# A vision tower's feed-forward attention: image-wise softmax, weights normalised by GpSimd, TensorE in row and column tiles

**Trace summary.** How to read it: one execution, slowest core, us unless ns; L and a number is a source line. 1 busy time by engine, 2 the same in 40 slices (tenths; PEclk the granted TensorE clock), 3 DMA queues, 4 the chain that set the end, 5 groups by cost and what they waited for, 6 DMA issues and landing times.

```text
span 1015.9 us, 19986 instructions
## 1 busy us (share of the span) xinstructions
PE 878.4 (86%) x6474; PEld 748.1 (74%) x6475; DVE 668.8 (66%) x2334; ACT 502.8 (49%) x1059; POOL 408.2 (40%) x495
## 2 busy tenths in 40 slices
PE   2489888999999999999999999999898888478881
PEld 1377777878887888878788887878787766468770
DVE  7255565595969687786969687775745555446662
ACT  1235455565565555565565556443343232068770
POOL 7011011132334435352524434252433444448995
PEclk9679899999999998999999999997675765579996
DMA  8675244133140404133140400000000140024434
GB/s 183 156 172 121 47 95 101 39 64 78 25 99 10 107 2 106 34 75 66 42 96 12 106 2 12 1 13 1 12 1 11 46 158 5 15 60 54 54 47 102
DMA packets 75762, 61.66 MB, mean 61 GB/s; under 512 B 8120, under 2 KB 72348, under 8 KB 75484
## 3 DMA queue, kind: packets, MB, share of 16 engines
q1 hardware_dynamic: 64684, 54.58, 23.1%
q0 software_dynamic: 7808, 4.83, 3.7%
q10 hardware_dynamic: 3184, 1.14, 0.6%
HBM read 51.45 MB, written 11.75 MB: 62 GB/s over the span
## 4 chain that ended last, share of the span: by engine, by line
PE 44%; issue 17%; POOL 16%; DVE 16%; SPq 3%; ACT 2%; DMA 1%; POOLq 0%; DVEq 0%; ACTq 0%
PE ps_t L898 8%; PE ps_a L942 4%; POOL rows_by_expert L856 4%; PE ps_e L929 4%; PE ps_s L909 3%; DVE x_ring L1402 3%; POOL rs_m L531 3%; PE ps_a L1056 3%; PE ps_a L1038 3%; PE ps_a L973 3%; POOL km L809 2%; POOL rs_f L801 2%; PE ps_e L918 2%; PE ps_f L966 2%; POOL h_rows L526 2%
## 5 line engine op out<-in xcount | busy, mean ns | idle before, releaser
L898 PE MATMUL ps_t<-xd,w_tok 124*128 124x256 f32 x672 | 210.0, 434 | 19.5 <-DVE xd L1575 19.5
L898 PEld LDWEIGHTS ps_t<-xd,w_tok 124*128 124x128 f32 x672 | 126.7, 203 | 44.3 <-issue 20.2
L1189 ACT ACTIVATE eT<-ps_e 65x260 f32<-65x260 f32 x128 | 49.1, 383 | 186.7 <-PE ps_e L918 185.1
L1189 ACT ACTIVATE xd<-arena 28x896 f32<-28x896 f32 x96 | 106.5, 1115 | 30.2 <-DMA arena<-in_x 28.4
L1530 DVE RECIPROCAL rcx<-ps_e 65x4 f32<-65x4 f32 x128 | 22.4, 175 | 140.9 <-PE ps_e L929 140.2
L809 POOL TENSOR_TENSOR km<-kT,head_mask 128x260 f32<-128x260 f32 x128 | 79.6, 631 | 81.7 <-PE ps_s L909 81.4
L801 POOL TENSOR_TENSOR rs_f<-ve_f,mhalf 65x4 f32<-65x4 f32 x32 | 38.5, 1203 | 172.5 <-DVE ve_f L1392 172.5
L918 PEld LDWEIGHTS ps_e<-ident,e 65*65 65x65 f32 x512 | 54.9, 160 | 59.8 <-issue 51.0
L929 PE MATMUL ps_e<-va,eT 65*65 65x17 f32 x1024 | 90.2, 223 | 7.8 <-ACT eT L1189 7.6
L909 PE MATMUL ps_s<-km,qT 128*65 128x260 f32 x256 | 94.7, 456 | 2.4 <-POOL km L809 1.3
L929 PEld LDWEIGHTS ps_e<-va,eT 65*65 65x65 f32 x1024 | 83.0, 157 | 16.2 <-ACT eT L1189 11.8
(11 more groups left out here) (244 smaller groups left out, 1989.1 us busy)
## 6 DMA issues: line engine op xcount, KB each, us to landing
arena<-in_x SPq DMA_DIRECT2D x192, 196.0 KB
osb<-rows_by_expert SPq DMA_DIRECT2D x40, 66.0 KB, 1.9
h_rows<-h SPq DMA_DIRECT2D x16, 130.0 KB
out<-h_rows SPq DMA_DIRECT2D x1, 2080.0 KB, 8.3
arena<-in_L_ffn_W SPq DMA_DIRECT2D x1, 2048.0 KB, 8.4
arena<-in_L_tok_W SPq DMA_DIRECT2D x1, 1176.0 KB, 5.7
h_rows<-hT_all SPq DMA_DIRECT2D x2, 512.0 KB
rows_by_expert<-ts,pos_i POOLq DMA_INDIRECT x64, 2.2
```

Of the source, the lines that this page charges most:

```text
L898: mm = nc.tensor.matmul(ps_t[:, 0:GI * NPP], w_tok[0:KP, s, :], xd[0:KP, :, s, :], start=(s == 0), stop=(s == STEPS - 1))
L1189: nc.scalar.activation(dst, src, ACT.Copy).then_inc(s, 1)
```

**Old kernel.**

| what | us |
|---|---|
| median of 3 runs | 1010.91 (1010.55 to 1011.89) |
| the profiled execution | 1017.64 |
| its span | 1015.9 |
| TensorE matmul busy in the span | 878.4 (86%) |
| VectorE busy | 668.8 (66%) |
| ScalarE busy | 502.8 (49%) |
| GpSimd busy | 408.2 (40%) |
| one full body, 486.8 to 533.6 | 46.8 |
| in it: TensorE, VectorE, ScalarE, GpSimd busy | 44.28, 36.96, 27.08, 19.80 |

**Task.**

```python
q = (x @ Wq + bq).reshape(B, S, NH, dh)            # B=64 images, S=65 tokens, NH=8 heads, dh=16
k = (x @ Wk + bk).reshape(B, S, NH, dh)
v = (x @ Wv + bv).reshape(B, S, NH, dh)
scores = jnp.einsum('bqhd,bkhd->bhqk', q, k) / jnp.sqrt(dh)
attn = jax.nn.softmax(scores, axis=-1)
ctx = jnp.einsum('bhqk,bkhd->bqhd', attn, v).reshape(B, S, D)
sa = ctx @ Wo + bo
x = _layernorm(x + sa, g1, beta1)                  # then 8 experts, each token to one of them
```

**Change tried.** F2 now treats one whole image in two slots. The scores of an image are two matmuls on the partitions 0 to 63 and 64 to 127, against four copies of k that ScalarE writes with a scale of one or zero for each feature. VectorE also sums the exponentials and takes the reciprocals; GpSimd multiplies the exponentials by them. The contexts come out transposed, on four strips of 32 output partitions, and ScalarE copies them to cxT. Scores, transposed weights and contexts share two banks. The ranks of the routing move from slot 3 and the score bank to slot 5 and another one. GpSimd's scatters come after the second half of the slice weights and the fourth image's weights.

```diff
-            def masked_k(g, u, p):
-                b, hf = u // 2, u % 2
-                upto(pool, s_s2p, UNITS, g, u - 1)
-                kv = kT[:, p, b * S:(b + 1) * S].unsqueeze(1).broadcast_to([D, UH, S])
-                mv = head_mask[:, hf * UH:(hf + 1) * UH].unsqueeze(2).broadcast_to([D, UH, S])
-                nc.gpsimd.tensor_tensor(km[:, u % 2, :, :], kv, mv, ALU.mult).then_inc(s_km, 1)
+            def attention_weights(g, b):
+                e = e2[:, b % 2, :, :].rearrange("p a n -> p (a n)").rearrange("p (h n) -> p h n", h=H)
+                upto(pool, s_er, GI, g, b + 1)
+                nc.gpsimd.tensor_tensor(e, e, sm2[:, b % 2, :].unsqueeze(2).broadcast_to([S, H, S]), ALU.mult).then_inc(s_en, 1)
...
-                masks(0, 1)
                 if F1:
                     rstd("f1", s_f1c, s_f1r, f1)
...
-                masks(2, 3)
                 if A1:
                     rstd("a1", s_a1c, s_a1r, g1)
-                masks(4)
+                if F2:
+                    attention_weights(f2, 0)
+                    attention_weights(f2, 1)
                 if F3:
                     rstd("f3", s_f3c, s_f3r, f3)
...
-                masks(6, 7)
+                if F2:
+                    attention_weights(f2, 2)
                 if A1:
                     weights(g1, 0)
+                    weights(g1, 1)
+                if F2:
+                    attention_weights(f2, 3)
                 if F4:
...
                     for b in range(GI):
                         pool.indirect_dma_start(xs_dram, bass.IndirectOffsetOnAxis(ap=pos_i[:, 1 - p, b:b + 1], axis=0),
                                                 ts[:, 1 - p, b, :], None).then_inc(s_scat[1 - p], 16)
-                if A1:
-                    weights(g1, 1)
...
-            def scores(g, u, pq):
...
-                nc.tensor.matmul(ps_s[0:S, 0:UW], qT[:, pq, b * S:(b + 1) * S],
-                                 km[:, u % 2, :, :].rearrange("p h s -> p (h s)"), start=True, stop=True)\
-                    .then_inc(s_s2p, 1)
+            def scores(g, b, pq):
...
+                upto(pe, s_s2, GI, g, b)
+                upto(pe, s_eT, GI, g, b - 1)
+                upto(pe, s_cT, GI, g, b - 1)
+                cols = slice(b * S, (b + 1) * S)
+                for t in range(2):
+                    rows = slice(64 * t, 64 * t + 64)
+                    mm = nc.tensor.matmul(ps_h[0:S, t * 512:t * 512 + SW].rearrange("p (r n) -> p r n", r=HR), qT[rows, pq, cols],
+                                          kT[rows, pq, :, cols], start=True, stop=True)
+                mm.then_inc(s_s2p, 1)
+
+            def weight_transposes(g, b):
+                upto(pe, s_en, GI, g, b + 1)
+                upto(pe, s_cT, GI, g, b)
+                upto(pe, s_s2, GI, g, b + 2 if b < GI - 1 or g < G - 1 else GI)
+                for h in range(H):
+                    c0 = (h // 4) * 512 + (h % 4) * S
+                    mm = nc.tensor.transpose(ps_h[0:S, c0:c0 + S], e2[:, b % 2, h // 4, (h % 4) * S:(h % 4 + 1) * S], ident[0:S, 0:S])
...
-                for h in range(UH):
-                    hd = hf * UH + h
-                    mm = nc.tensor.matmul(ps_e[0:S, c0 + h * VW:c0 + (h + 1) * VW], eT[:, u % 2, h * S:(h + 1) * S],
-                                          va[:, pq, b, hd * VW:(hd + 1) * VW], start=True, stop=True)
+                for r in range(HT):
+                    for t in range(4):
+                        h = HT * t + r
+                        mm = nc.tensor.matmul(ps_h[32 * t:32 * t + 32, CX0:CX0 + S],
+                                              va[:, pq, b * 4 + t, 2 * r:2 * r + 2, :].rearrange("p r n -> p (r n)"),
+                                              eT[:, h // 4, (h % 4) * S:(h % 4 + 1) * S], start=(r == 0), stop=(r == HT - 1))
...
-                            for b in range(GI):
-                                mm = nc.tensor.transpose(ps_f[:, b * S:(b + 1) * S], cx[:, p, b, :], ident[0:S, 0:S])
-                            mm.then_inc(s_cTp, 1)
...
+                            for r in range(HR):
+                                nc.scalar.activation(kT[:, p, r, :], ps_f[:, 0:R], ACT.Copy, scale=head_rows[:, r:r + 1]).then_inc(s_k, 1)
...
+                    if C_ and slot % 2 == 1:
+                        upto(act, s_cp, GI, gc_, bc + 1)
+                        if bc == 0:
+                            upto(act, s_saP, 1, gc_ - 1)
+                        copy(cxT[:, bc * S:(bc + 1) * S], ps_h[:, CX0:CX0 + S], s_cT)
```

More of the change, by code:

```diff
@@ L58, in vit_tower_kernel @@
     EPS = 1e-5
[L59 to L62, removed]
+    HT = H // 4
+    HR = H // 2
+    SW = (H // 2) * S
+    CX0 = SW
     T_SLOT = [2, 2, 2, 3, 3, 3, 3, 3]
@@ L67, in vit_tower_kernel @@
     X_AT = {0: ((0, 1, 1),), 2: ((0, 2, 0),), 3: ((0, 2, 1),), 4: ((1, 0, 0),), 5: ((1, 0, 1),), 7: ((1, 1, 0),)}
-    RANK0 = 300
-    XR = 4
+    XR = 3
     assert sum(T_SLOT) == STEPS and G % 2 == 0 and G >= 10
@@ L154, in vit_tower_kernel @@
         qT = sb("qT", [D, 2, R])
[L155 to L162, removed]
+        kT = sb("kT", [D, 2, HR, R])
+        va = sb("va", [S, 2, GI * 4, 2 * HT, DH2])
+        e2 = sb("e2", [S, 2, 2, SW])
+        eT = sb("eT", [S, 2, SW])
+        mx2 = sb("mx2", [S, 2, H])
+        sm2 = sb("sm2", [S, 2, H])
+        head_rows = sb("head_rows", [D, HR])
         cxT = sb("cxT", [D, R])
@@ L186, in vit_tower_kernel @@
         ps_f = ps("ps_f")
-        ps_s = ps("ps_s")
-        ps_e = ps("ps_e")
+        ps_h = ps("ps_h", 1024)
+        ps_s, ps_e = ps_h[:, 0:512], ps_h[:, 512:1024]
         s_ld = [sem(f"weights_loaded{k}") for k in range(8)]
@@ L202, in vit_tower_kernel @@
         s_wv2 = sem("wv_blocks_zeroed")
+        s_oe = sem("head_rows_ready")
         s_ldv = sem("wv_blocks_loaded")
@@ L267, in vit_tower_kernel @@
         s_e2 = sem("scores_exp")
[L268 to L273, removed]
+        s_es = sem("exp_sums")
+        s_er = sem("exp_sum_recips")
+        s_en = sem("attention_weights")
+        s_eTp = sem("attention_weights_T_psum")
+        s_eT = sem("attention_weights_T")
+        s_cp = sem("context_T_psum")
         s_cT = sem("context_T")
@@ L320, in vit_tower_kernel @@
         zb = osb[:, 6:8, :].rearrange("p a n -> p (a n)").rearrange("p (a n) -> p a n", a=NR)
-        xtT = km[:, :, :, :].rearrange("p a h n -> p a (h n)")[:, :, 0:128]
+        xtT = kT[:, :, 0, 0:128]
         w1c = oxT[:, :, :].rearrange("p a n -> p (a n)")[:, 0:2 * W1C].rearrange("p (a n) -> p a n", a=2)
@@ L431, in vit_tower_kernel @@
         wk_nat = x_ring[0:DH, 0, DH:2 * DH]
-        wv2 = kT[:, 0, 0:2 * DH]
-        wout_raw = km[:, :, :, :].rearrange("p a h n -> p (a h n)")[:, 0:4 * D]
+        wv2 = kT[:, 0, 0, 0:2 * DH]
+        wout_raw = kT[:, 1, :, :].rearrange("p r n -> p (r n)")[:, 0:4 * D]
         wsl_nat = x_ring[0:M, 1, 0:DH]
@@ L901, in patch_products @@
                         mm.then_inc(s_pt, 1)
-            def scores(g, u, pq):
-                b = u // 2
-                upto(pe, s_km, UNITS, g, u + 1)
-                if u == 0:
+            def scores(g, b, pq):
+                if b == 0:
                     upto(pe, s_q, 1, g)
-                upto(pe, s_s2, UNITS, g, u)
-                nc.tensor.matmul(ps_s[0:S, 0:UW], qT[:, pq, b * S:(b + 1) * S],
-                                 km[:, u % 2, :, :].rearrange("p h s -> p (h s)"), start=True, stop=True)\
-                    .then_inc(s_s2p, 1)
@@ L913, in exp_transposes @@
[L913 to L916, removed]
-                for h in range(UH):
-                    mm = nc.tensor.transpose(ps_e[0:S, h * S:(h + 1) * S], e2[:, u % 2, h * S:(h + 1) * S], ident[0:S, 0:S])
+                    upto(pe, s_k, HR, g)
+                upto(pe, s_s2, GI, g, b)
+                upto(pe, s_eT, GI, g, b - 1)
+                upto(pe, s_cT, GI, g, b - 1)
@@ L919, in exp_transposes, with contexts @@
                 mm.then_inc(s_eTp, 1)
[L921 to L924, removed]
+            def contexts(g, b, pq):
+                upto(pe, s_eT, GI, g, b + 1)
+                if b == 0:
                     upto(pe, s_v2, 1, g)
-                c0 = 300 + (u % 2) * UH * VW
-                for h in range(UH):
-                    hd = hf * UH + h
-                    mm = nc.tensor.matmul(ps_e[0:S, c0 + h * VW:c0 + (h + 1) * VW], eT[:, u % 2, h * S:(h + 1) * S],
-                                          va[:, pq, b, hd * VW:(hd + 1) * VW], start=True, stop=True)
+                for r in range(HT):
[4 more added lines that the diff above has]
+                                              eT[:, h // 4, (h % 4) * S:(h % 4 + 1) * S], start=(r == 0), stop=(r == HT - 1))
@@ L949, in body @@
                 for slot in range(8):
[L951 to L955, removed]
+                    gc_, bc, pc, C_ = (f3, GI - 1, p, F3) if slot < 2 else (f2, slot // 2 - 1, 1 - p, F2)
+                    if F2 and slot % 2 == 0:
```

(112 more changed lines are left out.)

22 lines of the change are left out of this document (removed).

**Forecast.** The prediction took TensorE, busy about 44.5 of a 46.8 us body, as the bound. Net gains of 0 to 1.5 us over eleven full bodies, say 8 us, plus 6 in the drain, gave 997 us, range 970 to 1032.

**Outcome.** Slower: a run takes 8.1% more time than it did.

| | before | after |
|---|---|---|
| median, us | 1011.4 | 1096.6 (1094.88 to 1098.72, 4 runs) |
| ratio to before, 95% interval | 1 | 1.0812 (1.0725 to 1.0899) |
| profiled execution, us / its span | 1017.64 / 1015.9 | 1094.88 / 1092.5 |
| TensorE matmul busy in the span | 878.4 (86%) | 873.9 (80%) |
| granted clock over the span | 0.873 | 0.819 |

The kernel became 8% slower. The gate product (`ps_f<-wg_sb,tT`), once in each body, serves as a mark: it stands at 674.7 us in the last body with patch products before and at 741.0 after. So 66 of the 77 us of span are lost by there, 9 in the drain, and 1 behind it. Of the 7.3 us by which each of the nine bodies grew, TensorE's waits are 4.9 and its longer busy time 2.4.

The account below looks back on a forecast made before the run.

Parts of the forecast that it names:

- TensorE's own work falls by 2 to 4 us a body, wait included: Full bodies, TensorE: division wait, context transposes, and overlapping score and context products together save 2 to 4 us a body.
- the prediction's terms for these products and transposes: TensorE, per body: scores 3.8 us to 2.8 at best, contexts 0 to 1.5 us less, four context transposes about 0.25 us removed.
- The wait for the division: TensorE waiting for VectorE's division of the context by row sums: 1.6 us a body, to be removed or shortened.
- The shared banks cost 1 to 2 us a body: One shared score and context bank pair makes TensorE's scores wait for ScalarE, costing about 1 to 2 us a body.
- The wait named: Scores of the next-but-one image wait for ScalarE's last copy of the slot before, about 1 to 2 us a body.
- GpSimd's scatters make the reciprocal root, and the normalisation behind it, slide by 1 to 2 us: Scatters behind the fourth image's weights end near 544; root, normalisation and transposes slide 1 to 2 us, eating much gain.
- the way to slower that the prediction named: Scatters end 4 us later than estimated, TensorE waits 2 us more in each of 13 bodies, some clock lost: 1037 us.
- The drain gains 6 us, as TensorE is busy there and has fewer columns to do: Drain, TensorE busy 37.3 of 40 us: fewer columns save about 1.5 us over each of four or five bodies, say 6.

**Why the prediction was wrong.**

The forecast was 997 us with a range of 970 to 1032; the kernel took 1096.6. The main cause: the new order of work makes TensorE wait 6.6 us a body in place of 1.7, mostly for two copies in ScalarE's queue, and behind the waits TensorE's clock falls to its lower level for a good part of each body (0.83 to 0.88 in full bodies, 0.95 to 0.98 before). A body grew by 7.3 us: 4.9 are the waits, and 2.4 are TensorE's busy time, which rose from 44.2 to 46.7 us although the same products at the upper level would take about 3 us less.

- *TensorE's own work falls by 2 to 4 us a body, wait included.* The products were sized about right. From start to start contexts went from 0.88 to 0.37 us an image and scores from 0.94 to 0.59, 3.4 us a body; 0.7 us of it are lost again where the tile shape changes, and the four transposes of the context, 0.25 us, went too. That makes 3.0 us without any wait, where the prediction's terms for these products and transposes allowed at most 2.75. The wait for the division, 1.6 us, went as well, but other waits took its place. The Trainium skill, "TensorE: Matmul & The Clock Gate", section "Part 3: Packing small matmuls — row/col tiling", says that products in different tiles of the array run at the same time. The trace agrees: sixteen instructions of 65 columns start 0.37 us ahead of the next product, where eight transposes of 65 columns take 0.48 us.
- *The shared banks cost 1 to 2 us a body.* This is the step that failed most. The wait named, scores behind ScalarE's last copy of the slot before, came to 3.1 us in the 240 us that were measured. A second one had no term at all: the contexts wait 3.9 us a body for ScalarE's copy of the transposed weights, which stands in its queue behind the copies of the slice scores, of the pixels and of the normalised rows. With the contexts' copy alone moved forward the kernel took 1068.5 us, with the weights' copy alone moved forward 1076.2.
- *GpSimd's scatters make the reciprocal root, and the normalisation behind it, slide by 1 to 2 us.* The root slid by 4.5 us (10.1 us behind the gate product, 5.6 before), since it now follows the last scatter without a gap. With the root alone put ahead of the scatters the kernel took 1062.3 us. This is much the way to slower that the prediction named: it feared scatters that end 4 us later than the 544 us it estimated, which is 6.8 us behind the gate product, and they end 10.1 behind it, 3.2 us later. The time given for this way, 1037 us, counted 2 us of waiting a body and little of the clock.
- *No term for the clock.* The sum took full bodies at the clock of before. With the root ahead of the scatters and both copies moved forward the kernel took 1037.6 us at a clock of 0.88 to 0.90, still waiting 2.7 us for VectorE at each body's start. With those waits filled by products that nobody reads it took 1010.2 us at 0.97 to 0.98: more work, 27 us less time. TensorE's busy time went from 45.5 to 44.1 us a body although 2.9 us of work were added, so an estimated 4 us a body had gone to the clock.
- *The drain gains 6 us, as TensorE is busy there and has fewer columns to do.* The drain lost 9 us (205.6 to 214.6). The columns are not fewer, since a context instruction has 65 of them for 17 before. The products still got shorter, with TensorE busy 176.5 us of the drain before and 156.4 after, but its waits there rose from 27.8 to 58.1 us. With the root ahead of the scatters and both copies moved forward the drain takes 204.5 us with 42.7 us of waits: some 10 us were lost to the queue orders, and what the products save there goes into waiting.

What stays open: whether the change would be faster than the kernel before (ratio 0.9971 with the waits filled, so no difference) if the last waits were removed and not filled. The one try, a shorter way on VectorE, took 1035.4 us and moved the waits together without removing them. Nor was the kernel before run with its own waits filled.

**What to carry to other kernels.**

When a change lets one step hold a shared buffer for longer, write down for every new wait where its releasing copy stands in its engine's queue, and what that copy stands behind: here two short copies of 0.2 and 0.6 us, behind work that had no connection with them, cost more than all that the tiles saved. Price a wait of a busy TensorE at more than its length, for the granted clock of the stretch behind it can halve (here sixteen instructions took 3.72 us in place of 2.00). A kernel at a clock of 0.98 has no gain of its own to set against that. A long issue of DMAs on an engine that also holds a link of the next body's first chain belongs behind that link.

**What the runs showed of the hardware that was not expected.**

Work that nobody needs shortened the run: six products of 256 columns in each body, 2.9 us, made it 27 us faster (1037.6 to 1010.2) by keeping the clock up.

Not every wait brought the clock down. Three waits of 0.92, 0.69 and 1.13 us within 6 us of each body went with a clock of 0.88 to 0.90, and so did a single wait of 2.3 us (0.90). With the three filled, a single wait of 1.3 us stood in each body, and the clock was 0.97 to 0.98. Shorter waits of 0.2 to 0.4 us are left out here. Whether the sum of the waits or their place in the body decides, these runs do not separate.

A change of tile shape shows in the trace as about 0.09 us each way. The first two rows are followed by column strips and by a product that uses the whole array; the four patch instructions are the same, and both stand at the upper clock level:

```profile
502.12 1.12 PE L887 MATMUL ps_t<-xd,w_tok 124*128 124x256 f32 x4
512.34 1.13 PE L887 MATMUL ps_t<-xd,w_tok 124*128 124x256 f32 x4
```

The strips start 1.05 us behind the first row, at 503.17, the other product 0.96 us behind the second, at 513.30; seven bodies show the same. The way back is alike: the last of the sixteen context instructions holds TensorE for 0.15 us before the next product starts, where a transpose of as many columns holds it for 0.06. The scores on two row halves do the same: their last instruction holds it for 0.31 us, where a score instruction on the whole array held it for 0.22 before. Eight such blocks a body, with two changes each, come to an estimated 1.4 us. The Trainium skill, "TensorEngine Tiling (Array Packing)", section "Key Properties", says that a change of tiling mode drains the engine. The trace agrees in that each change costs time; whether a drain is what it is spent on, the rows do not tell.

A small instruction of VectorE took the length of GpSimd's. In the kernel after, the multiplication of 65 x 32 elements lasts 1.01 us beside GpSimd's slice weights, where it took 0.18 us before with GpSimd idle (566.04 us):

```profile
530.03 1.04 POOL L854 TENSOR_TENSOR w<-w,mx 65x512 f32<-65x512 f32 x1 [7.59 <-DVE mx L1573]
530.11 1.01 DVE L1531 TENSOR_TENSOR rkb<-rkb,ohb 65x32 f32<-65x32 f32 x1
```

The Trainium skill, "SBUF — State Buffer", section "Summary: rules for kernel authors", says that a VectorE instruction with two inputs in SBUF and a GpSimd instruction that reads SBUF cannot run together: the one that is issued second is blocked until the first has finished. The two rows agree: VectorE's starts 0.08 us behind GpSimd's and ends with it.
